# Last batch's search four slots earlier with copies on ScalarE, experts' lists kept on chip, key rows written by ScalarE

### Which function is being tuned?

```python
logits = xf @ w_router                       # xf: all 8192 tokens
probs = softmax(logits); g, eidx = top_k(probs, 2)
masked = where(fe[None, :] == arange(E)[:, None], fg[None, :], -inf)
vals, idx = top_k(masked, CAP)               # E = 8, CAP = 320 tokens of each expert
tok = tok_of[idx]
xe = xf[tok]
h = relu(einsum('ecd,edf->ecf', xe, w1))     # d = 256, f = 512
ye = einsum('ecf,efd->ecd', h, w2) * gates[..., None]
y = zeros_like(xf).at[tok.reshape(-1)].add(ye.reshape(-1, d))
```

### What was edited?

In `layer0` the search of the last batch begins at slot 102 in place of 106. Of the last batch's copies of transposed scores, the 16 later ones that VectorE made (`copy_g`, half 0) go to ScalarE. The output pieces of the last batch (`out_fill` to `exp8`, `ROUTER_LAST`) come four slots earlier, its last rotary piece (`rope_fill`, `rope`, `rotate`) six to nine slots later, and the last `fill_wo` and `add_wo` up to one slot earlier. In `experts` the list goes straight from `table` to `chosen`, both in SBUF, by three transfers; the key rows are eight copies of ScalarE, two ahead of the first table copies and six behind them; GpSimd's fills of `vpad` stand between the experts; three constants are made once at the program's start. The diff, without declarations:

```diff
@@ -140,25 +138,24 @@
                 load_weights(1)
+                sp.wait_ge(setup, 1)
                 for e in range(E):
                     sp.wait_ge(table_copied, e + 1)
-                    sp.dma_start(list_d[e].rearrange("(h l) n -> h (l n)", l=LOW), table[0:HIGH, e % 2, :]).then_inc(list_out[e], 16)
-                    sp.wait_ge(list_out[e], 16)
-                    sp.dma_start(chosen[:, e, 0:2, :], list_d[e, 0:2 * P].rearrange("(s p) n -> p s n", p=P)).then_inc(list_in[e], 16)
-                    sp.dma_start(chosen[0:sizes[2], e, 2, :], list_d[e, 2 * P:CAP]).then_inc(list_in[e], 16)
+                    for st in range(3):
+                        rows = slice(st * (P // LOW), st * (P // LOW) + sizes[st] // LOW)
+                        sp.dma_start(chosen[0:sizes[st], e, st, :], table[rows, e % 2, :]).then_inc(list_in[e], 16)
                     if e + 2 < E:
...
                     if e == 0:
-                        sp.wait_ge(setup, 1)
                         for st in range(3):
...
                     sp.wait_ge(weights[e], 32)
-                    sp.wait_ge(list_in[e], 32)
+                    sp.wait_ge(list_in[e], 48)
 
...
@@ -182,32 +179,17 @@
 
-                nc.gpsimd.iota(lows[:, :], [[1, LOW]], base=0, channel_multiplier=0, allow_small_or_imprecise_dtypes=True)
-                nc.gpsimd.iota(highs[:, :], [[LOW, HIGH]], base=0, channel_multiplier=0, allow_small_or_imprecise_dtypes=True)
-                nc.gpsimd.iota(spare[:, :], [[P, 3]], base=B * T + 1, channel_multiplier=1, allow_small_or_imprecise_dtypes=True)
                 nc.gpsimd.memset(chosen[:, :, :, :], 0.0)
...
 
-                H = 4
                 ones_of = L.ones_of
-
-                pool.sem_inc(next_setup, 1)
                 nc.gpsimd.memset(ones_of, 1.0).then_inc(next_setup, 1)
-                pool.wait_ge(next_setup, 2)
+                pool.wait_ge(next_setup, 1)
                 nc.gpsimd.affine_select(out=ones_of, in_=ones_of, compare_op=ALU.is_ge, fill=0.0, base=-96, pattern=[[-3, H]],
                                         channel_multiplier=1).then_inc(next_setup, 1)
-                pool.wait_ge(next_setup, 3)
+                pool.wait_ge(next_setup, 2)
                 nc.gpsimd.affine_select(out=ones_of, in_=ones_of, compare_op=ALU.is_ge, fill=0.0, base=98, pattern=[[3, H]],
                                         channel_multiplier=-1).then_inc(next_setup, 1)
-                pool.wait_ge(next_setup, 4)
-                for k in range(2):
-                    for g in range(HS // H):
-                        nc.gpsimd.tensor_copy(L.ks[k][96:128, g * H:(g + 1) * H, :], ones_of[96:128, :].unsqueeze(2).to_broadcast([32, H, T])).then_inc(next_setup, 1)
-                pool.wait_ge(next_setup, 12)
-                for k in range(2):
-                    nc.gpsimd.memset(L.vpad[k][:, :, :, :], 1.0)
-                nc.gpsimd.memset(L.max_parts[:, :, :], 0.0)
-                nc.gpsimd.memset(L.xnT[:, :, 0:1], 0.0).then_inc(next_setup, 1)
 
...
@@ -215,6 +197,12 @@
                         gather(e + AHEAD)
+                    if e < 4:
+                        nc.gpsimd.memset(L.vpad[e // 2][:, 2 * (e % 2):2 * (e % 2) + 2, :, :], 1.0)
+                    if e == 4:
+                        nc.gpsimd.memset(L.max_parts[:, :, :], 0.0)
+                        nc.gpsimd.memset(L.xnT[:, :, 0:1], 0.0).then_inc(next_setup, 1)
+                pool.wait_ge(next_setup, 4)
                 pool.wait_ge(added[E - 1], 48)
...
@@ -240,7 +228,7 @@
                 def indices(e):
-                    dve.wait_ge(list_in[e], 32)
+                    dve.wait_ge(list_in[e], 48)
                     n = number[:, e, :]
...
@@ -248,7 +236,6 @@
 
-                dve.wait_ge(setup, 1)
                 for e in range(AHEAD):
...
@@ -308,12 +295,22 @@
                     if e > 1:
-                        act.wait_ge(list_out[e - 2], 16)
+                        act.wait_ge(list_in[e - 2], 48)
                     nc.scalar.copy(table[0:HIGH, e % 2, :].rearrange("p (l n) -> p l n", n=FIELDS),
...
 
+                def key_rows(k, g):
+                    act.wait_ge(next_setup, 3)
+                    nc.scalar.copy(L.ks[k][96:128, g * H:(g + 1) * H, :], L.ones_of[96:128, :].unsqueeze(2).to_broadcast([32, H, T])).then_inc(next_rows, 1)
+
+                key_rows(0, 0)
+                key_rows(0, 1)
                 for e in range(AHEAD):
                     copy_table(e)
+                key_rows(0, 2)
+                key_rows(0, 3)
+                for g in range(HS // H):
+                    key_rows(1, g)
                 for e in range(E):
...
@@ -395,7 +393,8 @@
         ROUNDS, TOP_BIT = 15, 28
-        SEARCH = FRAME * (B - 1) + 106
+        SEARCH = FRAME * (B - 1) + 102
+        ON_SCALAR = 16
         TAIL = {64: (53, 54), 65: (55, 56), 66: (57, 58), 67: (59, 60), 68: (61, 62), 69: (63,)}
...
@@ -522,16 +521,16 @@
         usual.rope_fill, usual.rope, usual.rotate = (80, 81, 83, 85), (82, 86), (87, 89)
-        last.rope_fill, last.rope, last.rotate = (75, 76, 78, 79), (77, 80), (81, 82)
+        last.rope_fill, last.rope, last.rotate = (83, 84, 86, 87), (85, 88), (90, 91)
         usual.scale_out, usual.turn_back = 75, 78
...
         usual.out_fill, usual.add_out, usual.squares = (88, 90, 96, 98), (94, 102), (95, 103)
-        last.out_fill, last.add_out, last.squares = (81, 82, 84, 85), (83, 86), (84, 87)
+        last.out_fill, last.add_out, last.squares = (77, 78, 80, 81), (79, 82), (80, 83)
         usual.residual, usual.mean_sq, usual.pow2, usual.scale_rms = (103, 106), 104, 105, 107
-        last.residual, last.mean_sq, last.pow2, last.scale_rms = (85, 88), 88, 89, 90
+        last.residual, last.mean_sq, last.pow2, last.scale_rms = (81, 84), 84, 85, 86
         usual.xf_fill, usual.xf_copy, usual.logits, usual.top, usual.exp8 = (112, 114), (113, 115), 117, 119, 120
-        last.xf_fill, last.xf_copy, last.logits, last.top, last.exp8 = (94, 96), (95, 97), 98, 99, 100
-        ROUTER_LAST = (101, 101, 102, 102, 103, 103)
+        last.xf_fill, last.xf_copy, last.logits, last.top, last.exp8 = (90, 92), (91, 93), 94, 95, 96
+        ROUTER_LAST = (97, 97, 98, 98, 99, 99)
 
...
@@ -862,9 +861,9 @@
                             values_g(f - 1, 7, (r - 3) // 4)
-                        if f == B and r in (9, 10, 12, 13):
+                        if f == B and r in (8, 10, 11, 12):
                             for j in range(4):
-                                fill_wo(f - 1, (9, 10, 12, 13).index(r), j, 1)
+                                fill_wo(f - 1, (8, 10, 11, 12).index(r), j, 1)
                         if f < B and r in (17, 18, 19, 21, 22, 23, 26, 27):
...
@@ -1166,16 +1165,16 @@
                             reciprocal_g(f, (r - 67) // 2)
-                        if r >= 71 and r % 2:
+                        if r >= 71 and r % 2 and not (f == B - 1 and (r - 71) // 2 >= ON_SCALAR):
                             copy_g(f, (r - 71) // 2)
...
                             reciprocal_g(f - 1, 31)
-                        if r in (1, 3, 5):
+                        if f < B and r in (1, 3, 5):
                             copy_g(f - 1, 29 + (r - 1) // 2)
-                        if r == (28 if f < B else 11):
+                        if r == (28 if f < B else 10):
                             add_wo(f - 1, 0)
-                        if r == (59 if f < B else 14):
+                        if r == (59 if f < B else 13):
                             add_wo(f - 1, 1)
...
@@ -1279,15 +1278,15 @@
 
-                def copy_g(b, p):
+                def copy_g(b, p, i=1):
                     g, qt = divmod(p, NT)
-                    act.wait_ge(s.g_turned, UNITS * b + 2 * p + 2)
+                    act.wait_ge(s.g_turned, UNITS * b + 2 * p + i + 1)
                     wait(act, s.g_pv, 2 * PAIRS * b + 2 * g + qt // 2 - 1)
...
                     off = qt % 2 * P
-                    nc.scalar.copy(pts_g[:, qt // 2, 1, 0:qt + 1, off:off + P],
-                                   PT[1][:, 0:(qt + 1) * P].rearrange("p (j q) -> p j q", q=P)).then_inc(s.g_copied_a, 1)
+                    nc.scalar.copy(pts_g[:, qt // 2, i, 0:qt + 1, off:off + P],
+                                   PT[i][:, 0:(qt + 1) * P].rearrange("p (j q) -> p j q", q=P)).then_inc((s.g_copied_v, s.g_copied_a)[i], 1)
 
...
@@ -1307,10 +1306,10 @@
                     if half == 0:
-                        act.wait_ge(s.w_ready, W.count(("rope", b, 4, 1)))
+                        act.wait_ge(s.w_ready, W.count(("v", b, 1) if b == B - 1 else ("rope", b, 4, 1)))
                         wait(act, s.mean_sq2, b)
                     for t in (2 * half, 2 * half + 1):
-                        nc.scalar.activation(dump2[:, t, :], xn[b % 2][:, t, :], ACT.Square, accum_out=ssq2[:, t:t + 1]).then_inc(s.ssq2, 1)
```

(25 more changed lines are left out.)

### Where does the old version spend its time?

The page is one execution under the profiler, slowest core; times in us unless marked ns, Lnnn a source line. Parts: engine busy times, 40 slices in busy tenths (PEclk is TensorE's granted clock), DMA queues, the critical chain, the costliest instruction groups (busy, mean ns, idle before and its releaser), DMA issues. The chain is left out here.

```text
span 4293.7 us, 104555 instructions
## 1 busy us (share of the span) xinstructions
PE 3886.7 (91%) x37020; PEld 2545.1 (59%) x37020; DVE 3031.7 (71%) x8812; ACT 2584.6 (60%) x6210; POOL 2458.6 (57%) x3902
## 2 busy tenths in 40 slices
PE   3999999999999999999999999758699999999998
PEld 1565656655656556655565566445466666666666
DVE  4676776776777767767767676772577878778776
ACT  2656556556566566565565565402477777777776
POOL 3657557566576575575665665566445455454552
PEclk8999999999999999999999999879899999999999
DMA  5323334334243243343342432124423324333230
GB/s 129 73 77 89 79 75 94 77 88 94 60 104 79 70 93 79 73 89 80 85 94 65 99 80 78 37 66 94 71 49 56 61 48 64 55 53 63 47 57 24
DMA packets 168162, 316.53 MB, mean 74 GB/s; under 512 B 21536, under 2 KB 111968, under 8 KB 162528
## 3 DMA queue, kind: packets, MB, share of 16 engines
q1 hardware_dynamic: 162528, 300.42, 33.3%
q0 software_dynamic: 3968, 5.25, 0.7%
q10 hardware_dynamic: 1152, 4.19, 0.3%
HBM read 126.43 MB, written 32.36 MB: 37 GB/s over the span
## 5 line engine op out<-in xcount | busy, mean ns | idle before, releaser
L1457 POOL TENSOR_SCALAR l_prob_wo<-l_prob_wo,l_recip_g 128x384 f32<-128x384 f32 (+3 forms) x768 | 927.5, 1218 | 293.3 <-DVE l_recip_g L965 289.3
L1964 DVE TENSOR_REDUCE l_neg_max<-l_bank 128x1 f32<-128x512 f32 x1024 | 680.8, 684 | 259.2 <-PE l_bank L1803 257.3
L2090 ACT ACTIVATE l_pts<-l_bank 128x512 f32<-128x512 f32 x1024 | 593.3, 597 | 296.1 <-PE l_bank L1818 287.3
L1279 ACT ACTIVATE l_prob_wo<-l_prob_wo,l_neg_max_g 128x128 f32<-128x128 f32 (+3 forms) x1024 | 571.1, 559 | 321.3 <-DVE l_neg_max_g L959 315.6
L946 DVE CUSTOM_DVE_ANT_0 l_bank<-l_bank,l_mask 128x128 f32<-128x128 f32 (+3 forms) x1024 | 501.1, 500 | 319.6 <-PE l_bank L607 311.5
L1271 ACT ACTIVATE l_pts<-l_bank 128x128 f32<-128x128 f32 (+3 forms) x1024 | 437.8, 437 | 416.5 <-PE l_bank L625 400.3
L959 DVE CUSTOM_DVE_ANT_0 l_prob_wo<-l_bank,l_bias 128x128 f32<-128x128 f32 (+3 forms) x1024 | 475.9, 483 | 279.3 <-PE l_bank L658 257.4
L669 PE MATMUL l_bank<-ident,l_prob_wo 128*128 128x128 f32 x2560 | 431.6, 284 | 81.2 <-POOL l_prob_wo L1457 36.0
L669 PEld LDWEIGHTS l_bank<-ident,l_prob_wo 128*128 128x128 f32 x2560 | 292.9, 142 | 315.1 <-issue 181.7
L1803 PE MATMUL l_bank<-next_ks,l_qs 96*128 96x512 bf16 x1024 | 393.5, 385 | 46.5 <-DVE l_neg_max L1964 23.1
L1818 PEld LDWEIGHTS l_bank<-l_qs,next_ks 128*128 128x128 bf16 x4096 | 303.5, 97 | 181.3 <-ACT l_pts L2090 30.6
(11 more groups left out here) (264 smaller groups left out, 8143.1 us busy)
## 6 DMA issues: line engine op xcount, KB each, us to landing
l_bias<-bias SPq DMA_DIRECT2D x128, 512.0 KB, 4.5
l_qs<-parts SPq DMA_DIRECT2D x192, 128.0 KB
l_qs<-l_qs SPq DMA_DIRECT2D x96, 256.0 KB
l_x<-in_x SPq DMA_DIRECT2D x32, 512.0 KB, 4.7
l_kT<-l_bias SPq DMA_DIRECT2D x128, 128.0 KB, 3.3
l_qT<-l_arena SPq DMA_DIRECT2D x128, 128.0 KB, 3.0
l_qT<-l_bias SPq DMA_DIRECT2D x128, 128.0 KB, 3.0
l_prob_wo<-in_Wo SPq DMA_DIRECT2D x15, 1024.0 KB, 4.8
```

The costliest lines, as they stand in the source:

```text
L1279: nc.scalar.activation(prob[qt][:, i, :], prob[qt][:, i, :], ACT.Exp, bias=neg_max_g[:, k:k + 1], scale=-1.0, accum_out=sums_g[:, k:k + 1] ...
L1457: nc.gpsimd.tensor_scalar(prob[qt][:, i, :], prob[qt][:, i, :], recip_g[:, k:k + 1], None, ALU.mult).then_inc(s.g_scaled, 1)
L1964: nc.vector.tensor_reduce(neg_max[:, n % (2 * UNITS):n % (2 * UNITS) + 1], S[n % SB][:, :], AX.X, ALU.max, negate=True).then_inc(s.max_rea ...
L2090: nc.scalar.activation(pts[:, q % 2, u % H, :, :], TB[u % 2][:, :].rearrange("p (j q) -> p j q", j=NT), ACT.Exp, scale=DS ** -0.5).then_in ...
```

### How long did it take before?

| | before |
|---|---|
| median of 3 runs | 4307.74 us (4303.22 to 4311.44) |
| the profiled execution's own time | 4295.71 us |
| its span | 4293.7 us |
| busy: TensorE, VectorE, ScalarE, GpSimd | 3886.7, 3031.7, 2584.6, 2458.6 us |
| mean granted clock of TensorE | 0.976 of full speed |

### Did it help?

Change in run time: -0.3%.

| | before | after |
|---|---|---|
| median (5 runs each, taken side by side) | 4304.01 us | 4287.72 us |
| span of the profiled execution | 4293.7 us | 4283.5 us |

The ratio is 0.997, with a 95% interval of 0.9957 to 0.9983: 13 us faster, 7 to 19 by the interval; the two medians lie 16.3 us apart. The change is real and small.

The account below looks back on a forecast made before the run. VectorE was taken to bound layer 0's end, and GpSimd's key rows to delay the experts' first gather. Savings of 10 + 15 = 25 us off 4307.74 gave 4283 us, between 4270 and 4295.

Parts of the forecast that it names:

- The experts' term: Experts' start: without GpSimd's key rows, ScalarE's first copy of gathered rows comes near 2863, not 2878.10: 15 us less.
- Layer 0's term: End of layer 0: copies taken off VectorE and search rounds moved earlier save 10 us, allowed 4 to 16.
- The failed step: End of layer 0: two search rounds of 3.66 us (2801.77 to 2805.43) leave the end for slots that have work already.
- The copies: End of layer 0: 16 copies leave VectorE for ScalarE, 7 us in all, some with a 0.99 us transpose wait.

### Why was the prediction right on the time and wrong on layer 0?

**The forecast in short.** 25 us less, 4283 us between 4270 and 4295: 15 from the experts' start, 10 from the end of layer 0. Measured: 4287.72 against 4304.01 us, ratio 0.997 (0.9957 to 0.9983). The direction and the range held, but the gain was overstated, and one of the two terms is wrong. That the time lies only 4.7 us from the forecast, with a term 12 us off, is in part luck: the kernel before took 4304.01 us beside the changed one and not the 4307.74 that the forecast started from, and the medians lie 16.3 us apart where the ratio gives 13 and the two traces 10.2.

**The main cause of the gain: the key rows no longer run on GpSimd ahead of its gathers.** The experts (from their first weight load to layer 1's first load) took 159.1 us instead of 173.0. With the key rows alone put back on GpSimd they took 170.7 and the kernel 4300.28 us. The clearest mark is ScalarE's first copy of the gathered rows: it came 46.2 us after the first weight load before, 31.3 to 31.9 us in all five traces with the key rows on ScalarE, and 44.1 us with them put back. So 12.6 of the 14.7 us at this copy are the key rows'. The rest, 2.1 us, is what the lists on chip, GpSimd's fills of `vpad` and zeros (3.8 us of its time ahead of the gathers before) and the smaller edits can have brought; none of these was tried alone. (Behind this copy the five traces scatter, and their experts took 155.7 to 161.3 us.) The rows held the start up in two ways that the trace tells apart. VectorE's tables and indices were ready 27.5 us after the first weight load, in place of 17.0 (26.7 with the rows put back); and then the gather still waited for GpSimd, to 36.4 us. Both are gone, which is 19.1 us at the gather.

**The experts' term was right in size.** Forecast: the first copy of gathered rows 15 us earlier, held by ScalarE's blocks of 1.8 to 2.4 us for some 3 us after TensorE's transposes begin. Measured: 14.7 us earlier, six blocks in 10.88 us, that is 1.81 each. One piece of it was not foreseen: the second gather took 6.06 us beside a VectorE product, so the transposes began only 1.9 us, and ended only 0.4 us, before ScalarE was free.

**Layer 0's term was wrong: -10 us forecast, +1.8 measured** for the tail (from the first output copy of the last batch's grouped attention to the experts; 136.7 to 138.5 us). It has three parts of 3 to 8 us with different signs:

| part | how | tail, us |
|---|---|---|
| 16 copies to ScalarE | with the copies alone 128.8 against 136.7 | -7.9 |
| pieces moved | with pieces and copies 132.2 against 128.8 | +3.4 |
| search four slots earlier, output products up to one | all three 138.5 against 132.2 | +6.2 |
| sum | | +1.8 (rounded) |

They are differences of single traces: the layer 0 of before gave tails of 133.1 and 136.7, that of after 137.5 and 138.5. The first part is therefore between 4 and 8 (taken back alone from the full change it was 5.3); the other two rest on the groups of eight slots, cut at the output copies, where several traces agree: the group with the earlier search's first rounds took 18.9 to 19.5 us in all three traces that have them there, and 12.8 to 13.3 in all four that don't; the group before it took 14.2 to 15.4 us in all four traces with moved pieces, and 11.84 in the three without.

**The failed step** is that two search rounds, of 3.66 us in the forecast's row, leave the end and move into slots that have work already. The forecast took off the end what left it and put nothing on the slots that took it in. Neither side came out so.

The slots: the group that takes the first rounds in took 18.89 us with the earlier search and 12.80 with the search put back to slot 106 (and the last output products with it). Of these 6.1 us only 1.9 come once the search begins; 4.2 come ahead of it. Two slots before the search TensorE transposes the gates (L803). After the change the router's last step on VectorE was not done by then, so TensorE waited 3.86 us, and the attention's scores behind it came late. With the earlier search, TensorE, then VectorE's copy just ahead of the search's first step:

```profile
2732.38 1.12 PE L803 MATMUL l_bank<-ident,gate_of 128*128 128x128 f32 x4 [3.86 <-DVE gate_of L1106]
...
2737.86 0.69 DVE L977 COPY l_pts<-l_bank 128x512 f32<-128x512 f32 x1 [1.25 <-PE l_bank L668]
```

With the search put back, the same two:

```profile
2736.75 1.12 PE L803 MATMUL l_bank<-ident,gate_of 128*128 128x128 f32 x4
...
2732.64 0.68 DVE L977 COPY l_pts<-l_bank 128x512 f32<-128x512 f32 x1
```

The copy comes 12.8 us into its group (from 2725.08) with the earlier search and 8.6 us (from 2724.06) without. Before the change, with router and search both four slots later, the same transposes waited 2.99 us, a group later. That a later transpose alone would save the 4.2 us was not tried.

The end: it gave back little, 23.3 to 21.3 us from the last output copy to the experts, because it is not the search that sets it. Before, TensorE at the end of layer 0:

```profile
2809.54 8.84 PE L725 MATMUL l_bank<-l_qs,l_outT 128*128 128x256 f32 x32
2818.22 0.28 PE L820 MATMUL l_bank<-l_ks,parts 128*128 128x1 f32 x2
2819.32 3.69 PE L725 MATMUL l_bank<-l_qs,l_outT 128*128 128x256 f32 x16 [0.83 <-DVE l_xp L1031]
...
2823.29 3.62 PE L725 MATMUL l_bank<-l_qs,l_outT 128*128 128x256 f32 x16
```

After:

```profile
2809.85 0.58 PE L819 MATMUL l_bank<-l_ks,parts 128*128 128x1 f32 x2 [2.33 <-DVE l_ks L1137]
2810.37 3.25 PE L685 MATMUL l_bank<-l_pts,l_v 128*64 128x256 f32 x16
2814.35 3.69 PE L724 MATMUL l_bank<-l_qs,l_outT 128*128 128x256 f32 x16 [0.73 <-issue]
...
2818.32 3.62 PE L724 MATMUL l_bank<-l_qs,l_outT 128*128 128x256 f32 x16
2822.88 7.14 PE L724 MATMUL l_bank<-l_qs,l_outT 128*128 128x256 f32 x32 [0.94 <-DVE l_xp L1030]
```

Both times 64 output products follow the last attention product, 16.2 us before (8.84 + 3.69 + 3.62) and 14.5 after (3.69 + 3.62 + 7.14). Before, the search's last sums (L820) ran between them and its last step ended at 2825.83, ahead of the last product at 2826.91, so they were hidden already. After, a last step of the search stands ahead of the last attention product, and TensorE waits 2.33 us for its scan: the earlier rounds freed slots that other steps of the same search filled.

Even the 2 us that the end gave back go with the clock at which its products begin. The first 4.4 us of this end (stretch, us, busy us with count of TensorE, its weight loads, VectorE, ScalarE, GpSimd, then granted clock, DMA share, GB/s) before, after, and with the key rows put back on GpSimd, where layer 0 is that of after; then TensorE's first output products in this last trace:

```profile
2808.62:2813.00 4.38, 4.33 (x12) 3.71 (x13) 2.98 (x5) 0.59 (x1) 0.00 (x0) 0.50 0.01 4
...
2813.67:2818.00 4.33, 3.65 (x18) 3.23 (x19) 0.00 (x0) 0.58 (x1) 0.00 (x0) 0.99 0.00 0
...
2811.04:2815.40 4.36, 3.68 (x9) 3.00 (x10) 0.00 (x0) 0.58 (x1) 0.00 (x0) 0.50 0.01 4
...
2811.72 5.69 PE L719 MATMUL l_bank<-l_qs,l_outT 128*128 128x256 f32 x16 [0.73 <-issue]
```

In that trace the same code's first 16 products took 5.69 us, mostly at 0.50 (1.2 GHz), in place of 3.69 at 0.99 (close to 2.4 GHz), and the end 23.3 us, as before the change.

**A part that was not priced** is the move of the pieces. It has no term in the forecast; the group where the output pieces now bring in the router's products (88 matmuls in place of 64) went from 11.84 to 15.41 us, and stayed there with the search put back to slot 106. In two other traces with the moved pieces it took 14.2 and 14.3 us at a granted clock of 1.00, where the two of 15.41 had 0.89. (By the diff the rotary piece moved eight or nine slots later, and not six to nine as the description of the change has it.)

**The copies** were priced at 7 us and a wait, and measured between 4 and 8: right in kind.

**The times could not show this.** With the experts' change alone the kernel took 4282.91 us, with all of it 4287.72, and the intervals of the ratios, 0.9935 to 0.9971 and 0.9957 to 0.9983, overlap. A gain of 10 us from layer 0's part does not fit these intervals; that it costs 2 to 5 us is possible by the traces and not settled by the times.

### What carries over to other kernels?

Work moved from an end into earlier slots wins only what the end is really bound by: look first for what runs beside it there, here 15 us of products that could not start earlier, and price the slots that take the work in, with what must stand ahead of it on other engines: here TensorE's transposes of the gates met a router that was not done. Put setup for a later stage on an engine whose queue holds nothing urgent behind it, and look at the neighbours' durations, not only at its own: here GpSimd's key rows delayed the gathers twice, once through the queue and once through VectorE. Where single runs scatter by 10 us, compare groups of slots in the traces to split a change of 10 us into parts.

### What did the runs show of the hardware?

GpSimd's eight blocks of key rows took 28.8 us, and yet the shortest was nearly as quick as ScalarE's 1.81 us. The view of that source line before the change (duration ns: least, median, most):

```profile
L205 POOL COPY next_ks<-scratch x8: 1892/3015/7162, 2835.4 to 2861.1; 32x2048 bf16<-32x2048 bf16 x8
```

A block's time goes from 1.89 to 7.16 us, and VectorE's steps beside them from 1.49 to 3.18 and from 0.17 to 1.82 us: the two engines slowed each other. The Trainium skill's page "SBUF — State Buffer" says in its section "Who interferes with whom" that a VectorE instruction with two inputs in SBUF contends with a GpSimd instruction that reads SBUF. In its section "SBUF: two separate sides" it says that the one of the two that starts first holds the shared ports for its whole length. The trace agrees: in the kernel before, the first 5.49 us product began at 2835.33, ahead of GpSimd's block at 2835.41, and was not slowed; that block was the one of 7.16 us, and the products behind it took 3.18, 2.90 and 7.06 us in place of 1.49, 1.22 and 5.49. The step of 1.82 us has a single input, so the rule for two inputs does not account for all of it.

After the change a gather beside the 5.49 us product took 6.06 us, issued 0.26 us behind the product's start, where the next, free of it, took 1.67. What held it was not tried alone.

In the tail, groups of the same kernel with the same work took 19.05, 16.13 and 18.58 us at mean granted clocks of 0.69, 0.91 and 0.68 (0.5 would be all at 1.2 GHz, 1.00 all at 2.4). Before, without search rounds, TensorE was busy 10.24 of 13.08 us and had 1.00. With the search it waits for VectorE between short runs of products (14.62 of 19.93 us busy), at 0.67 to 0.69 in that trace. A group at the lower clock is 2.5 to 3 us longer here. The same code's tails 3.6 us apart go with this too: in the shorter one the first two groups with search rounds had 0.79 in place of 0.69 and 0.67, and took 18.54 and 17.61 us in place of 19.93 and 19.88. Whether the clock made the groups longer, or longer waits lowered the clock, was not tried alone.
